# The radial network of a graph kernel: from three of its rounds to the ends of seven, and a one-byte mask

## The edit

The setup loads all edge lengths at once (80 partitions: 10 blocks of 2,500 edges, 8 centres each) and makes the embedding of all edges there, which stays in SBUF. The three layers are computed in chunks, 8 tiles at the end of round 0 and 7 at the ends of rounds 1 to 6 each; the layers' results stay in SBUF until the weight rows are stored. On TensorE and ScalarE a chunk follows the last pair of its round; a chain that goes on in the next round waits on TensorE for the chunk's end. The radial parts of rounds 3, 6 and 7 are gone, with the tensors radial and hidden. The mask's type is one byte instead of bf16.

```diff
-        mask = sb("mask", [128, E], BF16)
+        mask = sb("mask", [128, E], U8)
-        mw0 = sb("mw0", [NB, HID])
+        mw0 = sb("mw0", [BLOCKS * NB, BLOCKS, HID])
+        length = sb("length", [BLOCKS * NB, WIDE])
+        emb = sb("emb", [BLOCKS * NB, WIDE])
...
+        AFTER = {0: range(0, 8), **{r: range(7 * r + 1, 7 * r + 8) for r in range(1, 7)}}
...
@@ sync: setup, rounds
-            setup(mw0[:, :], a["mlp_w0"])
+            for q in range(BLOCKS):
+                setup(length[q * NB:(q + 1) * NB, :],
+                      a["edge_weight"][q * WIDE:(q + 1) * WIDE].unsqueeze(0).to_broadcast([NB, WIDE]))
...
+            for q in range(BLOCKS):
+                sp.dma_start(mw0[q * NB:(q + 1) * NB, q, :], a["mlp_w0"]).then_inc(s["setup_out"], 16)
...
-                    if r == 3:
-                        wait(sp, "rad_rdy", g - 2, sep=True)
-                        sp.dma_start(length[b], a["edge_weight"][bass.ds(g * C, C)].unsqueeze(0)
-                                     .to_broadcast([NB, C])).then_inc(got_ew[b], 16)
-                    if r == 6:
-                        wait(sp, "m1_ps", g - 2, sep=True)
-                        sp.dma_start(emb_in[b], radial[bass.ds(g, 1)].rearrange("o n c -> (o n) c")
-                                     ).then_inc(got_rad[b], 16)
-                    if r == 7:
-                        wait(sp, "m3_ps", g - 2, sep=True)
-                        sp.dma_start(hid2[b][0:HID], hidden[bass.ds(g, 1)].rearrange("o n c -> (o n) c")
-                                     ).then_inc(got_hid[b], 16)
...
+            def weight_stores(r):
+                for g in AFTER.get(r, ()):
+                    wait(sp, "m3_sb", g)
+                    transfer(sp, edge_rows(edge_w, g), w_rows[g % 2], put_w[g % 2])
...
                 loads(r, 0, Parts(r, 0))
+                weight_stores(r - 1)
@@ tensor
+                if part.starts:
+                    for i in (1, 2, 3):
+                        wait(pe, f"m{i}_sb", AFTER[r - 1].stop - 1)
                 gcn3(A)
...
-            rounds(pe, body)
+            def radial(r):
...
+                n, stop = AFTER[r].start, AFTER[r].stop
+                for i in range(n, stop + 2):
+                    if i < stop:
+                        q, lo = divmod(i, WIDE // C)
+                        wait(pe, "m1_sb", i - 1)
+                        mm(ps["h1"][0:HID, 0:C], mw0[:, q, :], emb[:, lo * C:(lo + 1) * C], start=True, stop=True
+                           ).then_inc(s["m1_ps"], 1)
+                    if i - 2 >= n:
+                        wait(pe, "m3_sb", i - 3)
+                        wait(pe, "m2_sb", i - 2)
+                        by_rows("h3", hid2[i % 2], mw2[:, :]).then_inc(s["m3_ps"], 1)
+                    if n <= i - 1 < stop:
+                        wait(pe, "m2_sb", i - 2)
+                        wait(pe, "m1_sb", i - 1)
+                        mm(ps["h2"][0:HID, 0:C], mw1[:, :], hid1[(i - 1) % 2], start=True, stop=True
+                           ).then_inc(s["m2_ps"], 1)
+            rounds(pe, body, radial)
@@ scalar: setup, then the chunk after the last pair
+            f(emb[:, :], emb[:, :], ACT.Square, bias=centre[0:BLOCKS * NB, 0:1], scale=float(NB - 1)
+              ).then_inc(s["emb_sq"], 1)
+            act.wait_ge(s["emb_sq"], 1)
+            f(emb[:, :], emb[:, :], ACT.Exp, scale=-0.5).then_inc(s["emb_exp"], 1)
...
+                        f(hid1[i % 2], ps["h1"][0:HID, 0:C], ACT.Silu, bias=mb[:, 0:1]).then_inc(s["m1_sb"], 1)
...
+                        f(w_rows[i % 2], rows("h3"), ACT.Copy).then_inc(s["m3_sb"], 1)
...
+                        f(hid2[(i - 1) % 2][0:HID, :], ps["h2"][0:HID, 0:C], ACT.Silu, bias=mb[:, 1:2]
+                          ).then_inc(s["m2_sb"], 1)
...
             def finish(r):
                 late(Parts(r, PAIRS - 1), 0)
                 late(Parts(r, PAIRS - 1), 1)
                 if r == 7:
                     normed_b(PAIRS - 1)
+                radial(r)
@@ vector: setup
+            v.tensor_scalar(emb[:, :], length[:, :], 0.0, 1.0, ALU.max, ALU.min).then_inc(s["emb_lo"], 1)
...
+            v.scalar_tensor_tensor(out=emb[:, :], in0=length[:, :], scalar=1.0, in1=emb[:, :],
+                                   op0=ALU.is_le, op1=ALU.mult).then_inc(s["emb_rdy"], 1)
```

More of the change, by code:

```diff
@@ L23 @@
 BF16 = mybir.dt.bfloat16
+U8 = mybir.dt.uint8
 I32 = mybir.dt.int32
@@ L41 @@
 HID = 64
+BLOCKS = 10
+WIDE = E // BLOCKS
 SLOPE = 0.01
@@ L98, in gnn_kernel @@
         table = [dram(f"table{r}", (E + 1 if r < 3 else 2 * E, D)) for r in range(8)]
-        radial = dram("radial", (2 * PAIRS, NB, C))
-        hidden = dram("hidden", (2 * PAIRS, HID, C))
         edge_w = dram("edge_w", (E, D))
-        mask = sb("mask", [128, E], BF16)
+        mask = sb("mask", [128, E], U8)
         ident = sb("ident", [128, 128])
@@ L140, in gnn_kernel @@
         mb = sb("mb", [HID, 2])
-        centre = sb("centre", [NB, 1])
+        centre = sb("centre", [128, 1])
+        centre_i = sb("centre_i", [128, 1], I32)
+        length = sb("length", [BLOCKS * NB, WIDE])
+        emb = sb("emb", [BLOCKS * NB, WIDE])
         eps_col = sb("eps_col", [128, 3])
@@ L190, in gnn_kernel @@
         found = sb("found", [P, J, P])
[L191 to L196, removed]
         hid1 = [work[b][0:HID, 1, 0:C] for b in range(2)]
@@ L223, in gnn_kernel @@
             "step0 step3 step7 step8 "
-            "rad_sq rad_x rad_exp rad_rdy m1_ps m1_sb m2_ps m2_sb m3_ps m3_sb "
+            "emb_lo emb_sq emb_exp emb_rdy m1_ps m1_sb m2_ps m2_sb m3_ps m3_sb "
             "xg_T xg_sb up_ps msg msg_step mid_T mid_sb1 mid_sb2 msgo_ps run_T pads"
@@ L231, in gnn_kernel @@
         got_prep = pair_sem("got_prep")
-        got_ew = pair_sem("got_ew")
-        got_rad = pair_sem("got_rad")
         got_w = pair_sem("got_w")
@@ L238, in gnn_kernel @@
         put_l3 = pair_sem("put_l3")
-        put_rad = pair_sem("put_rad")
-        put_hid = pair_sem("put_hid")
-        got_hid = pair_sem("got_hid")
         put_w = pair_sem("put_w")
@@ L286, in transfer @@
                 eng.dma_start(dst[lo:hi], src[lo:hi]).then_inc(sm, 16)
+        CHAIN_AT = {r: PAIRS * (n + 1) - 1 for r, n in enumerate((0, 1, 2, 2, 3, 4, 5))}
         FREED = {0: 0, 3: 1, 7: 2, 8: 3}
@@ L311, in __init__ @@
                 self.beside = r not in ALONE and not (r == 6 and not self.third)
+                self.starts = r > 0 and r not in ALONE and isinstance(k, int) and k == 0
             def before(self):
@@ L330, in gnn_kernel @@
         sum_bank = ("z", "x2T")
-        hid1_bank = ("h1", "x2T")
-        hid2_bank = ("h2", "h3")
+        AFTER = {0: range(0, 8), **{r: range(7 * r + 1, 7 * r + 8) for r in range(1, 7)}}
+        assert AFTER[6].stop == 2 * PAIRS
         def rounds(eng, body, finish=None):
@@ L351, in gnn_kernel @@
         n_setup_in = [0]
+        SETUP_OUT = (7 + BLOCKS) * 16
         @block.sync
@@ L391, in _ @@
                 setup(mb[:, i:i + 1], a[f"mlp_b{i}"].rearrange("(p o) -> p o", o=1))
-            sp.wait_ge(s["setup_dve"], 2)
+            sp.wait_ge(s["setup_dve"], 3)
             for r in range(3):
@@ L489, in _ @@
                             sp.wait_ge(put_l3[b], LOAD * PAIRS)
[L490 to L493, removed]
                 peeled = PEELED.get(r, 1)
@@ L550, in _ @@
                       allow_small_or_imprecise_dtypes=True).then_inc(s["setup_pool"], 1)
-            pool.iota(centre[:, :], pattern=[[0, 1]], base=0, channel_multiplier=-1,
-                      allow_small_or_imprecise_dtypes=True).then_inc(s["setup_pool"], 1)
+            pool.iota(centre_i[:, :], pattern=[[0, 1]], base=0, channel_multiplier=1
+                      ).then_inc(s["setup_pool"], 1)
             pool.wait_ge(s["setup_pool"], 4)
@@ L588, in _ @@
                     pool.wait_ge(s["cols"], 3)
-                    pool.wait_ge(s["setup_out"], 7 * 16)
+                    pool.wait_ge(s["setup_out"], SETUP_OUT)
                     for b in range(2):
@@ L788, in gcn3 @@
                     wait(pe, "h3_sb", t - 1)
-                    if r == 6 and k == 1:
-                        wait(pe, "m2_sb", 1)
                     wait(pe, "h2_sb", t)
@@ L799, in local_rows @@
                     to_rows(f"h{i}", (h1T, h2T)[i - 1][b]).then_inc(s[f"loc{i}_ps"], 1)
[L801 to L833, removed]
                 A, B = 0, 1
@@ L837, in body @@
                     edge_in(A)
-                    radial_1(A)
                     edge_in(B)
-                    radial_1(B)
                     edge_out(A)
-                    radial_2(A)
                     edge_out(B)
-                    radial_2(B)
-                    radial_3(A)
-                    radial_3(B)
                     return
+                if part.starts:
+                    for i in (1, 2, 3):
+                        wait(pe, f"m{i}_sb", AFTER[r - 1].stop - 1)
                 gcn3(A)
@@ L876, in body @@
                     local_rows(B, 2)
```

(106 more changed lines are left out.)

## The program it belongs to

```python
def _radial_embedding(r):                         # NB = 8, R_MAX = 1.0
    x = jnp.clip(r / R_MAX, 0.0, 1.0)
    centers = jnp.arange(NB, dtype=jnp.float32) / (NB - 1)
    sigma = 1.0 / (NB - 1)
    emb = jnp.exp(-0.5 * ((x[:, None] - centers[None, :]) / sigma) ** 2)
    emb = emb * NB ** 0.5 * (r <= R_MAX).astype(jnp.float32)[:, None]
    return emb
...
emb = _radial_embedding(edge_length)              # 25,000 x 8
h = jax.nn.silu(emb @ mlp_w0 + mlp_b0)            # 25,000 x 64
h = jax.nn.silu(h @ mlp_w1 + mlp_b1)
w = (h @ mlp_w2 + mlp_b2).reshape(-1, 4, MUL)     # 25,000 x 128, used with the gathered rows
```

## The kernel as it stood

| | |
|---|---|
| median of 3 runs | 4121.18 us (4117.8 to 4123.71) |
| the profiled execution's own time | 4119.41 us |
| its span in the profile | 4117.6 us |
| granted TensorE clock, mean | 0.792 of full speed |
| busy: PE, DVE, ACT, POOL | 2988.7, 3178.9, 2326.6, 2203.9 us |
| moved by DMA | 592.85 MB, mean 144 GB/s |

### Profiler output for the unedited kernel

How to read it: one execution, slowest core, us unless ns; L and a number is a source line. 1 busy time by engine, 2 the same in 40 slices (tenths; PEclk the granted TensorE clock), 3 DMA queues, 4 the chain that set the end, 5 groups by cost and what they waited for, 6 DMA issues and landing times.

```text
span 4117.6 us, 80158 instructions
## 1 busy us (share of the span) xinstructions
PE 2988.7 (73%) x16150; PEld 2262.4 (55%) x16150; DVE 3178.9 (77%) x10386; ACT 2326.6 (57%) x5908; POOL 2203.9 (54%) x2216
## 2 busy tenths in 40 slices
PE   5988878878878883222588878887999655466665
PEld 5986666656656662221466656664455455455443
DVE  7888888879989996877788878886333488776666
ACT  0007777767767774444689979887444466521111
POOL 1007777745545554555345445553444455477776
PEclk8559999999999995555799999998555555587776
DMA  3326676686666677888555645554444588733332
GB/s 94 93 67 164 188 193 189 191 163 149 147 126 152 147 149 134 162 161 157 137 154 158 164 133 163 159 153 123 128 119 119 143 211 212 182 105 98 98 98 78
DMA packets 793885, 592.85 MB, mean 144 GB/s; under 512 B 87884, under 2 KB 708509, under 8 KB 793804
## 3 DMA queue, kind: packets, MB, share of 16 engines
q1 hardware_dynamic: 723404, 449.52, 39.5%
q0 software_dynamic: 70400, 142.50, 19.0%
HBM read 342.79 MB, written 250.71 MB: 144 GB/s over the span
## 4 chain that ended last, share of the span: by engine, by line
DVE 28%; issue 17%; PE 17%; POOL 15%; ACT 13%; DMA 5%; SPq 2%; DVEq 1%; ACTq 1%; POOLq 0%
POOL g_src L561 8%; POOL g_dst L561 4%; DVE run L1457 4%; ACT x_out L944 3%; ACT e_out L944 3%; DVE z_st L1406 3%; POOL out_dram L615 3%; DMA work<-in_edge_weight_dram 3%; PE ps_e L648 3%; PE ps_h L822 2%; SPq L286 2%; DVE u_st L1406 2%; DVE v_sb L1501 2%; DVE v_sb L1498 2%; PE ps_h L671 2%
## 5 line engine op out<-in xcount | busy, mean ns | idle before, releaser
L561 POOL DMA_INDIRECT g_src<-table,index_slot_or_local x1000 | 978.2, 978 | 907.3 <-PE ps_e L637 499.9
L561 POOL DMA_INDIRECT g_src<-table,index_slot_or_zero x600 | 607.3, 1012 | 535.8 <-PE ps_e L637 313.2
L642 PE MATMUL ps_r<-ident,run 128*125 128x128 f32 x600 | 127.2, 345 | 451.5 <-DVE run L1457 449.0
L1457 DVE TENSOR_TENSOR_SCAN run<-mask,run,ps_e 128x500 f32<-128x500 f32 (+1 forms) x275 | 344.0, 1251 | 139.8 <-PE ps_e L637 114.3
L944 ACT ACTIVATE x_out<-v_sb,u_nb,u_rs 125x128 f32<-125x128 f32 x1000 | 411.5, 494 | 0.0
L561 POOL DMA_INDIRECT g_src<-in_x_dram,index_src x200 | 211.3, 1056 | 334.9 <-PE ps_xT L637 257.2
L642 PEld LDWEIGHTS ps_r<-ident,run 128*125 128x125 f32 x600 | 97.4, 231 | 514.6 <-DVE run L1457 403.7
L637 PE MATMUL ps_e<-ident,g_src 125*128 125x125 f32 x1300 | 237.2, 314 | 138.3 <-DMA g_src<-table,index_slot_or_local 109.4
L637 PEld LDWEIGHTS ps_e<-ident,g_src 125*128 125x128 f32 x1300 | 178.9, 164 | 251.6 <-issue 189.3
L770 PE MATMUL ps_h<-x2T,w_gcn 128*128 128x500 f32 x500 | 263.7, 610 | 51.9 <-ACT x2T L944 37.5
L648 PEld LDWEIGHTS ps_h<-w_gcn,h2T 128*125 128x125 f32 x2000 | 255.0, 192 | 65.8 <-issue 62.8
(11 more groups left out here) (251 smaller groups left out, 8051.1 us busy)
## 6 DMA issues: line engine op xcount, KB each, us to landing
table<-e_out SPq DMA_DIRECT2D x400, 224.0 KB
g_dst<-table SPq DMA_DIRECT2D x300, 224.0 KB
x_in<-in_x_dram SPq DMA_DIRECT2D x200, 224.0 KB
out_dram<-x_out SPq DMA_DIRECT2D x200, 224.0 KB
table<-loc SPq DMA_DIRECT2D x150, 224.0 KB
loc<-table SPq DMA_DIRECT2D x150, 224.0 KB
g_src<-table,index_slot_or_local POOLq DMA_INDIRECT x1000
work<-in_dst_ext_dram SPq DMA_DIRECT2D x50, 250.5 KB
```

The costliest lines, as they stand in the source:

```text
L561: pool.indirect_dma_start(out=dst[:, j, :], out_offset=None, in_=src, in_offset=bass.IndirectOffsetOnAxis(ap=index[:, j:j + 1], axis=0)).t ...
L642: i = nc.tensor.transpose(rows(bank)[:, j, :], src[:, j * P:(j + 1) * P], ident[:, :])
L1457: v.tensor_tensor_scan(run[b][:, :], mask[:, bass.ds(g * C, C)], xT[b][:, :] if r == 0 else ps[e_bank(r, b)][:, 0:C], run[1 - b][:, C - 1: ...
```

## Forecast, written ahead of the run

The prediction took the radial network to pace rounds 3 (edge-weight load loop), 6 (PE at 1.2 GHz) and 7 (DMA traffic). Removing 231 us and adding 127 (chunks 119, setup 8) gave 4017, shaded to 4025 us, range 3950 to 4105.

## Timing with the edit

Change in run time: +1.6%.

The changed kernel takes 4184.26 us (median of 4 runs, 4182.94 to 4184.77) where the kernel before takes 4120.01 us: a ratio of 1.0155, 95% interval 1.0137 to 1.0172. It is 64 us slower; 4025 us was forecast.

What follows compares the result with a forecast made beforehand.

Steps and rivals of the forecast that it cites:

- The step that failed: At seven round ends: a chunk of 21 PE steps of about 1.0 us lasts about 25 us at 2.4 GHz.
- The forecast of how much of a chunk the gap hides: At each round end the gap hides only part of a chunk: about 17 us exposed each, 119 us together.
- The way to the other side that was named: After idle gaps chunks run at 1.2 GHz, 1.86 us a step, 43 us each: 4138 us; chance of slower 0.10.
- The removal: Radial work gone from rounds 3, 6 and 7 saves 86, 105 and 40 us, together 231 us.
- Round 6: Falls from 15.1 to about 10.5 us a pair, where eight gathers of 0.94 us plus gaps bind: 105 us.
- Round 3: Drops from 16.8 to about 13.3 us a pair, near round 7's need for as much gather and table traffic: 86 us.
- Round 7: Meets DVE's 11.0 us a pair and ends near 11.6 us a pair: 40 us.
- The setup: Before the rounds: its transfers and wide DVE passes add about 8 us.
- the forecast's own sum of 4017: Whole kernel: 231 us removed less 127 us added, net 104 us, gives 4017 us, shaded to 4025.

## Afterwards

### Why the prediction was wrong

**The main cause.** The layers' chunks (7 or 8 tiles of the radial network's three layers at each of seven round ends) hold up the next round's work, and they run at TensorE's 1.2 GHz level. With the layers left out the kernel takes 3967 us against 4184 with them: the chunks cost 217 us, more than the 155 us that all the rest of the change gains. A chunk's 21 steps take about 1.93 us each, 45 us from end to end, while the next round's gathers wait 29 to 36 us for TensorE. With the layers padded with zeros to 128 rows and columns, the chunk was granted 2.4 GHz after its first steps, a step took 1.00 us, and the kernel 4066 us; with bf16 operands, which shorten a step to about 0.6 us at the 1.2 GHz level, 4039 us.

**The step that failed** is the sentence that gave a chunk "about 25 us at 2.4 GHz" and 17 us of exposure, 119 us together. It took the 1.00 us of a matmul of the chain over the node rows, in round 4, and carried it to matmuls of another shape. Round 4 of the kernel before (length, busy by engine, granted clock, DMA share, GB/s):

```profile
2002.00:2415.00 413.00, 352.13 (x2296) 266.01 (x2296) 361.22 (x1240) 363.93 (x999) 197.60 (x197) 0.99 0.56 153
```

Its clock was 0.99; the chunk's was 0.50. The warning stood in the prediction itself: the same layers in round 6 of the kernel before took 1.86 us each, in a stretch where PE was busy 344.69 of 347 us and the granted clock was 0.50. A busy PE had not raised the clock there, and it did not in the chunk: busy 32.30 of 34.00 us at 0.50. The Trainium skill, page "TensorE: Matmul & The Clock Gate", section "What's actually happening", says that the clock follows how busy PE has been recently, and that activity releases the throttle; by that rule the chunk would soon have run at 2.4 GHz and lasted about the 25 us of the forecast. The trace of this chunk does not agree, and the measurement decides.

The forecast of how much of a chunk the gap hides was not what failed. In the kernel with the padded layers a chunk lasted 27 us, and all chunks cost 4066 - 3967 = 99 us, of which 10 come from a longer setup (round 1's first gather at 859.3 us against 849.5); that is 13 us at each end, where 17 were forecast for 25.

**The way to the other side that was named is the one that came true:** chunks at 1.86 us a step, 43 us each, 240 us exposed in all, 4138 us. Measured were 45 us each and 217 us. That way had a chance of 0.10; the rows of round 6 should have given it most of the weight. Two things in it were off. It laid the low level to idle gaps, but the padded chunks had as long a gap and rose to 2.4 GHz. And its 4138 us rested on the same removal as the forecast, which was too large, so the kernel came out 46 us above it.

**The removal was too large by 55 us.** By the kernel with the layers left out, rounds 3, 6 and 7 got shorter by 49.0, 126.7 and 0.4 us; forecast were 86 (25 x 3.4 is 85), 105 and 40.

- Round 6 was right in kind: 10.4 us a pair against a forecast of 10.5, and eight gathers with their gaps, 8 x (0.94 + 0.30) = 9.9 us, are most of what is left. The 22 us beyond the forecast came mostly at the round's beginning and end: its second and third pair took 13.4 and 13.0 us instead of 20.3 and 19.8, and from its last pair's first gather to the next round's were 24.4 us instead of 35.0.
- Round 3 came down only to 14.4 us a pair (14.7 in the changed kernel), not 13.3. The radial loop is gone, but the chain now goes through the loads of the stored tables, at a DMA share of 0.94. From the chain that ended last, over two pairs of round 3 in the changed kernel:

```profile
1806.29 1.04 SPq L279
1807.43 6.32 DMA loc<-table
1818.35 1.26 DVE run L1418
1833.00 1.52 SPq L279
1834.62 7.22 DMA loc<-table
```

  That round 7 moved its traffic in 13.3 us did not mean that round 3 could: round 7 before moved 205 GB/s at a DMA share of 0.82, round 3 now 173 at 0.94. The loads were not tested by themselves; that they bind is read from this chain and from the 14.4 us in the kernel with the embedding alone.
- Round 7 did not get shorter at all: 13.39 us a pair before, 13.34 after, although its hidden rows, two matmul groups and two copies a pair are gone and its DMA share fell from 0.82 to 0.59. Its traffic was not its limit. Its chain (here in the changed kernel) runs in a ring through VectorE and ScalarE, each waiting for the other's last piece, and none of its links is radial:

```profile
3507.16 0.17 DVE e_nb L1398
3507.45 0.15 ACT e_out L913
...
3509.09 1.17 ACT e L913 x4
3510.26 1.18 ACT loc L913 x4
3511.46 0.70 DVE e L1522
3512.19 0.70 DVE e L1525
3512.91 0.70 DVE e L1527
...
3516.06 1.27 DVE run L1418
...
3521.10 0.15 ACT e_out L913
```

  From one ACT e_out to the next are 13.65 us. The chain of the kernel before goes through the same ring, with 13.56 us from the ACT e_out at 3415.76 to the one at 3429.32. The prediction took VectorE's busy time, 11.0 us a pair, for the floor. That the ring is the floor is read from these two chains; no run loosened it.

**The setup** cost 7 us up to round 1's first gather in the changed kernel (839.3 to 846.2), 10 with the layers left out and 11 with the embedding alone; 8 were forecast. With the layers left out but the weight rows stored at the round ends, rounds 1, 2 and 5 were still 5, 4 and 2 us longer than before; which part of the change does that stays open.

**The mask** changed nothing that can be seen: the scans that read TensorE's edge transposes take 1.255 us at the median against 1.253.

**The sum with measured terms:** 4123 - 176 (rounds 3, 6 and 7) + 21 (the other stretches up to round 7's end in the kernel with the layers left out, the setup's part among them) = 3968; measured were 3967. Against the forecast's own sum of 4017 the chunks were 98 us dearer (217 for 119), the removal 55 us smaller (176 for 231) and the rest 13 us dearer (21 for 8): 4183, measured 4184.

### What to carry to other kernels

Work moved into a gap is free only for as long as the gap lasts, and on an engine that runs in order the rest delays everything behind it: 45 us of work into a gap whose gathers began to wait after 10 us cost 31 us, seven times. Price moved instructions by their own rows, in their own shape and at the clock that they had, not by faster relatives elsewhere in the trace. If they must move, try them padded: here zeros up to 128 rows and columns brought the kernel from 4184 to 4066 us. And before counting a round's removed work as a gain, follow the chain through one pair: what was not on it returned nothing in round 7, though the DMA share fell from 0.82 to 0.59.

### What the runs showed of the hardware

- TensorE stayed at its 1.2 GHz level while busy 32.30 of 34.00 us with matmuls of 64 to 80 rows and 64 or 125 columns of weights in fp32; with the same number of matmuls, padded with zeros to 128 rows and 125 or 128 columns, the granted clock in the middle of the chunk was 1.00 and the step went from 2.04 to 1.00 us. Making each matmul larger made the kernel 118 us faster. These rows tell of these two shapes; what the chip counts they don't tell.
- With bf16 operands the steps took 0.62 to 0.66 us instead of 1.93 to 2.07, with half as many matmul instructions and at the same granted clock of 0.50.
- A change between two of ScalarE's functions cost a table load of 1.28 us at the start of the chunk; the activation behind it began 0.01 us after the load's end.
